# Layer 1's attention: the order of a batch's row tasks on TensorE, ScalarE and VectorE

### Which function is being tuned?

```python
scores = einsum('bghnd,bgsd->bghns', query, key) / D_HEAD ** 0.5
scores = where(mask, scores, finfo.min)
attention = softmax(scores, axis=-1)
out = einsum('bghns,bgsd->bghnd', attention, value)
x = x + tanh(g_xattn[1]) * (out.reshape(b, n, 512) @ w_out.T)
# then, on the normalized rows of x
selected = argmax(softmax(layernorm(x) @ gate_w.T + gate_b), axis=-1)   # one of 8 experts
```

### What does the change do?

On TensorE the transposes of the rows go right behind the scores, and the output product goes between the two halves of the transposes of the probabilities. On ScalarE the high part of the rows is copied one step earlier in the queue, ahead of the second exponential of the odd step (whose order of execution then has the next step's scores and transposes ahead of it), and the rows are normalized behind the second exponential of the even step and no longer between the copies of the odd one. On VectorE the low part goes ahead of the division, the first part of the choice to the end of the odd step, and its last three parts behind the residual. The one-hot is made by a tensor_tensor with a broadcast operand, where it was a tensor_scalar with a scalar from memory.

```diff
--- before.py
+++ after.py
@@ -1083,10 +1083,6 @@
                 first, second, _ = tasks1(k)
                 if 1 <= k <= QUADS1:
                     probs_copy(k - 1, 0)
-                if first is not None:
-                    rowsT_high(first)
-                if second is not None:
-                    norm_rows(second)
                 if 1 <= k <= QUADS1:
                     probs_copy(k - 1, 1)
                 if k == QUADS1 + 1:
@@ -1101,8 +1097,12 @@
                 if 1 <= k <= QUADS1:
                     act.wait_ge(o1_mm, 2 * k)
                     act.copy(rows1(k - 1), bank[6]).then_inc(o1_copy, 1)
+                if tasks1(k + 1)[0] is not None:
+                    rowsT_high(tasks1(k + 1)[0])
                 if k < QUADS1:
                     exp1(k, 1)
+                if first is not None:
+                    norm_rows(first)
                 for n in range(*EX_STEPS[k]):
                     expert_high(n)
             act.wait_ge(eb_loaded, 32)
@@ -1398,7 +1398,7 @@
                 elif part == 3:
                     done = dve.tensor_copy(idxf[:, :], idx1[:, 0:1])
                 elif part == 4:
-                    done = dve.tensor_scalar(oneh[:, b, :], iota8[:, :], idxf[:, :], None, ALU.is_equal)
+                    done = dve.tensor_tensor(oneh[:, b, :], iota8[:, :], idxf[:, :].broadcast_to([P, NE]), ALU.is_equal)
                 else:
                     done = dve.tensor_tensor(chosen[:, b + 1, :], chosen[:, b, :], oneh[:, b, :], ALU.add)
                 done.then_inc(g1_part, 1)
@@ -1470,24 +1470,23 @@
             for k in range(QUADS1 + 3):
                 first, second, third = tasks1(k)
 
-                def part(n):
+                def parts(first_part, last_part):
                     if third is not None and third < B - 2:
-                        choose(third, n)
+                        for n in range(first_part, last_part):
+                            choose(third, n)
 
                 if k < QUADS1:
                     mask_add(k, 0)
-                part(0)
+                if first is not None:
+                    rowsT_low(first)
                 if 2 <= k < QUADS1 + 2:
                     rows(k - 2)
-                part(1)
                 if k < QUADS1:
                     maxima1(k, 0)
-                part(2)
+                parts(1, 2)
                 if k < QUADS1:
                     mask_add(k, 1)
-                part(3)
-                if first is not None:
-                    rowsT_low(first)
+                parts(2, 3)
                 if k == QUADS1 + 1:
                     rowsT_low(B - 1)
                     dve.wait_ge(g1_rank, 1)
@@ -1496,12 +1495,13 @@
                     ranks(0, B - 2, bank[2][:, 0:(B - 2) * NE])
                     expert_low(24)
                     expert_low(25)
-                part(4)
                 if k < QUADS1:
                     maxima1(k, 1)
-                part(5)
                 if first is not None:
                     residual1(first)
+                parts(3, CHOICE)
+                if second is not None and second < B - 2:
+                    choose(second, 0)
                 if k == QUADS1 + 1:
                     residual1(B - 1)
             for part in range(CHOICE):
@@ -1917,21 +1917,20 @@
                 first, second, _ = tasks1(k)
                 if k < QUADS1:
                     scores(k)
+                if first is not None:
+                    rows_T(first)
                 if k >= 2:
                     rows_back(k - 2)
                 if k >= 1:
                     probs_T(k - 1, 0)
                 if first is not None:
-                    rows_T(first)
+                    rows_out(first)
                 if k >= 1:
                     probs_T(k - 1, 1)
                 if second is not None:
                     norm_T(second)
                 if k >= 1:
                     values(k - 1, 0)
-                if first is not None:
-                    rows_out(first)
-                if k >= 1:
                     values(k - 1, 1)
                 if second is not None:
                     gate1(second)
```

### Where does the old version spend its time?

How to read it: one execution, slowest core, us unless ns; L and a number is a source line. 1 busy time by engine, 2 the same in 40 slices (tenths; PEclk the granted TensorE clock), 3 DMA queues, 4 the chain that set the end, 5 groups by cost and what they waited for, 6 DMA issues and landing times.

```text
span 1099.1 us, 15737 instructions
## 1 busy us (share of the span) xinstructions
PE 1031.4 (94%) x5835; PEld 857.1 (78%) x5835; DVE 609.6 (55%) x1069; ACT 515.5 (47%) x1187; POOL 418.9 (38%) x334
## 2 busy tenths in 40 slices
PE   7999999999999999999999999989999888886498
PEld 5888788888888888888888888767878656665386
DVE  6712345555555555555555556855658578886443
ACT  4322345555555555555555545533132577775232
POOL 2400433333333333333333323536205476664254
PEclk9999989999999999999999999999999899999599
DMA  9836622222222222222222222321002111112220
GB/s 293 245 105 193 192 85 87 88 86 85 79 93 86 88 83 88 85 87 84 84 88 85 87 84 95 98 77 49 1 1 68 49 58 41 57 49 86 60 95 21
DMA packets 80698, 97.87 MB, mean 89 GB/s; under 512 B 8670, under 2 KB 43230, under 8 KB 80624
## 3 DMA queue, kind: packets, MB, share of 16 engines
q1 hardware_dynamic: 78224, 92.66, 27.2%
q0 software_dynamic: 2400, 4.21, 1.2%
HBM read 77.70 MB, written 22.81 MB: 91 GB/s over the span
## 4 chain that ended last, share of the span: by engine, by line
PE 83%; DVE 6%; ACT 3%; issue 3%; DMA 2%; POOL 2%; SPq 0%; POOLq 0%; DVEq 0%; ACTq 0%
PE PS L438 23%; PE PS L439 23%; PE PS L440 23%; PE PS L1687 5%; PE PS L1999 4%; PE PS L1582 1%; DVE work L1436 1%; ACT work L1066 1%; PE PS L1874 1%; DVE max L1443 1%; PE PS L1861 1%; POOL work L792 1%; PE PS L1912 1%; PE PS L1978 1%; DVE arena L1261 1%
## 5 line engine op out<-in xcount | busy, mean ns | idle before, releaser
L438 PE MATMUL PS<-arena 128*128 128x512 f32 (+1 forms) x1016 | 375.4, 370 | 16.2 <-DVE arena L1150 7.6
L440 PE MATMUL PS<-arena 128*128 128x512 f32 (+1 forms) x1016 | 370.9, 365 | 0.0
L439 PE MATMUL PS<-arena 128*128 128x512 f32 (+1 forms) x1000 | 364.9, 365 | 0.0
L730 POOL TENSOR_TENSOR work<-work,rinv 128x1024 f32<-128x1024 f32 x64 | 121.3, 1896 | 339.3 <-DVE rinv L1252 339.3
L438 PEld LDWEIGHTS PS<-arena 128*128 128x128 f32 x1016 | 193.4, 190 | 54.3 <-issue 10.6
L440 PEld LDWEIGHTS PS<-arena 128*128 128x128 f32 x1016 | 193.1, 190 | 31.2
L439 PEld LDWEIGHTS PS<-arena 128*128 128x128 f32 x1000 | 190.6, 191 | 28.3
L940 ACT ACTIVATE work<-PS,nmax 128x256 f32<-128x256 f32 x256 | 119.2, 471 | 68.3 <-DVE nmax L1236 68.3
L1236 DVE TENSOR_REDUCE nmax<-PS 128x2 f32<-128x512 f32 x128 | 87.7, 686 | 78.6 <-PE PS L440 78.6
L933 ACT CAST arena_end<-PS 128x512 fp32r<-128x512 f32 x64 | 37.5, 586 | 179.8 <-PE PS L440 179.8
L438 PE MATMUL PS<-arena,arena_end 128*128 128x512 f32 x264 | 108.8, 412 | 2.2 <-DVE arena_end L1245 1.5
(11 more groups left out here) (171 smaller groups left out, 1342.2 us busy)
## 6 DMA issues: line engine op xcount, KB each, us to landing
arena<-Kscr SPq DMA_DIRECT2D x64, 256.0 KB, 3.0
arena<-Vscr SPq DMA_DIRECT2D x64, 256.0 KB, 2.7
raw<-in_Wq SPq DMA_DIRECT2D x32, 256.0 KB, 3.6
Kscr<-arena SPq DMA_DIRECT2D x32, 256.0 KB, 2.8
Vscr<-arena SPq DMA_DIRECT2D x32, 256.0 KB, 2.9
raw<-in_Wo SPq DMA_DIRECT2D x32, 256.0 KB, 3.6
raw<-in_expertT SPq DMA_DIRECT2D x32, 256.0 KB, 2.8
XR<-XW SPq DMA_DIRECT2D x8, 257.0 KB, 3.8
```

Source lines behind the costliest of these rows:

```text
L438: pe.matmul(acc, w[0], m[0], start=first, stop=False)
L439: pe.matmul(acc, w[0], m[1], start=False, stop=False)
L440: return pe.matmul(acc, w[1], m[0], start=False, stop=last)
L730: pool.tensor_tensor(pr, pr, rinv[:, c % 2, :].unsqueeze(2).broadcast_to([P, QUAD, KEYS]), ALU.mult).then_inc(p_norm, 1)
```

### How fast was the old version?

| | |
|---|---|
| time, median of 3 runs | 1099.95 us (1098.48 to 1100.78) |
| the profiled execution's own time | 1100.93 us |
| its span in the trace | 1099.1 us |
| share of the span, PE / DVE / ACT / POOL | 94% / 55% / 47% / 38% |
| 920 to 940 us: busy of 20 us, PE / DVE / ACT / POOL | 17.80 / 17.01 / 14.21 / 13.50 us |
| the same stretch: granted clock of PE | 1.00 |
| an addition of the mask, or the maxima, of one half (DVE) | 1.2 us |
| a subtraction of the maxima of one half (POOL) | 1.90 us |
| an exponential of one half (ACT) | 1.06 us |
| the two copies of one half's transposed probabilities (ACT) | 1.06 us |

### What was predicted before the run?

No engine was taken as full: four engines hand one tile round, 16.23 us a batch. Gains of 2.4 us from six and a half batches and 0.6 at the stage's end gave 1099.95 - 3.0 = 1097.0 us, range 1094.3 to 1100.4.

### Did it help?

Faster: a run takes 0.61% less time than it did.

The kernel with the change takes 1092.37 us (median of 5 runs, 1091.01 to 1095.76), before 1099.95; the ratio is 0.9939 with a 95% interval of 0.9926 to 0.9953.

What follows compares the result with a forecast made beforehand.

Steps and rivals of the forecast that it cites:

- The even step's queue should run without a hole, about 8.0 us: TensorE, even step: scores 0.9, transposes 1.0, first half 1.0, output product 2.8, second half 1.0, values 1.3, with handovers about 8.0 us.
- The one-hot shrinks to about 0.15 us and goes behind the maxima: VectorE: the one-hot's 0.97 us, which ended together with a GpSimd operation, shrinks to about 0.15 and goes behind the maxima.
- The second exponential starts 9.35 us after the scores: Even step: second maxima end and the second exponential starts about 9.35 us after the scores, where it was 10.28.
- From there to the next batch's scores 6.5 us: ScalarE: normalized rows (0.83 us) now stand behind the exponential, so exponential to next scores takes about 6.5 us, before 5.95.
- the size per batch and its count: A two-step batch takes about 9.35 + 6.5 = 15.85 us, 0.38 less; six and a half batches give 2.4 us.
- the end of the stage: Residual of batch 6 ready earlier, GpSimd's power on the chain to the last expert chunks: an estimated 0.6 us gained.
- The strongest way to the other side: Normalized rows await bias, or earlier row transposes delay second exponential; ScalarE loses 0.83 us or more per batch: about 1103 us.

### Why was the prediction wrong in its size?

The forecast was 1097.0 us in a range of 1094.3 to 1100.4; the kernel took 1092.37. The direction was right, the gain of 7.6 us was two and a half times the 3.0 forecast.

**The main cause of the gain** is that both ways to the even step's second exponential became shorter. ScalarE starts it when GpSimd has subtracted the second maxima, which VectorE must find first, and when ScalarE has copied out the values' product, which stands ahead of it in its queue and which TensorE must make first. TensorE's way is shorter because the product of a batch's rows with the output weights (12 matmuls, 2.8 us) now runs while ScalarE copies the transposed probabilities; TensorE used to stand for 1.03 us there, with the product behind. VectorE's way is shorter because the last parts of the expert's choice, the one-hot with its 0.97 us among them, now stand behind the second maxima. The traces, in us for one batch:

| kernel | subtraction ends | copy starts | exponential starts | from there to the next batch |
|---|---|---|---|---|
| before | 10.06 | 9.80 | 10.28 | 5.95 |
| before, only the end of the choice moved behind the maxima | 9.52 | 10.14 | 10.63 | 5.94 |
| after, the end of the choice back ahead of the maxima | 10.23 | 8.38 | 10.26 | 6.31 |
| after, the output product back between the values' halves | 9.11 | 9.50 | 9.98 | 7.21 |
| after, the normalized rows back between ScalarE's copies | 9.11 | 8.39 | 9.14 | 5.94 |
| after | 9.10 | 8.39 | 9.13 | 6.32 |

The first three columns count from the even step's scores. The exponential starts either 0.03 us behind the end of the subtraction or 0.48 to 0.49 behind the start of the copy, whichever is later. Before, the two were 0.2 us apart, so one way shortened alone gives almost nothing: with only the choice moved in the kernel before it was 0.3% slower (1102.5 us), and with the end of the choice put back in the kernel after the gain was gone (1100.35 us). With the product alone put back the kernel took 1108.3 us (1105.0 in the profiled execution), and a batch 17.2 us instead of 15.45; there the residual, and with it the bias of the normalized rows, is late as well. The product's new place needs VectorE's low part of the rows early: with the low part alone put back behind the second addition of the mask the kernel took 1114.6 us, and TensorE waited 2.98 us for it. With the product late, the low part early or late made no difference (1108.3 and 1108.9 us). So the effects don't add up, and no share of the 7.6 us can be given to each. The earlier transposes of the rows, their earlier high part and the earlier first part of the choice were never put back alone; what they give is not shown.

**"The even step's queue should run without a hole, about 8.0 us": right in the number, wrong in what made the hole before.** It took 8.17 us. The forecast had TensorE wait in the kernel before until VectorE's split of the rows was ready. The product started 6.13 us after the scores there, and 5.85 in the kernel after with the product alone put back, where the split is done sooner: that wait was worth about 0.3 us. With the product's new place as well the step fell by another 1.19 us, from 9.36 to 8.17, and there the wait was for ScalarE's copies.

**"The one-hot shrinks to about 0.15 us and goes behind the maxima": right in the number, open in the reason.** It took 0.17 us. The new form of the instruction has no part in it: alone in the kernel before it still took 0.97 us, ending with GpSimd's subtraction, and the kernel stayed at 1099.4 us; the old form at the new place took 0.25 us and the kernel 1092.2. The page "SBUF — State Buffer" of the Trainium skill, section "Who interferes with whom", says that a VectorE instruction with two SBUF inputs contends with a GpSimd instruction that reads SBUF. The trace agrees: the tensor_tensor of 0.97 us that ended at 934.02 ran beside a GpSimd subtraction that ended at 934.00.

**"The second exponential starts 9.35 us after the scores": too late by 0.22.** It started at 9.13, where it was 10.28. VectorE ended the second maxima 7.13 us after the scores, where it had taken 8.09, close to what the forecast had. What the forecast left out is ScalarE's copy of the values' product: before, the exponential started 0.22 us behind the end of the subtraction, with that copy ahead of it, and after only 0.03.

**"From there to the next batch's scores 6.5 us": too long by 0.18.** It took 6.32, where it was 5.95. ScalarE's queue did hand part back, as forecast. With the normalized rows at their old place again it took 5.94 us, a batch 15.08 and the kernel 1090.3 us, so their place costs 0.37 us a batch, where the forecast had 0.55.

**The step that failed is the size per batch and its count.** The batch was forecast as a small difference of two large terms, 9.35 + 6.5 us, 0.38 us less than before. They measured 9.13 and 6.32; both errors of 0.2 us fell the same way and doubled the gain to 0.78. Six and a half batches at 0.78 us would have given 5.1 us where 2.4 were forecast. The rest, about 2.5 us, is the end of the stage, forecast at 0.6. The last even step that has scores has only 0.23 us handed back behind it, and gained 1.5 us by itself (9.64 to 8.18); the last even step of all, without scores, gained 2.38. Measured from the scores of the first even step with row tasks to the last scores, the kernel after takes 5.5 us less, and behind them 1.9 less. Why the very last step gained more than the others no run isolates; the traces show that its transposes of the rows started 4.84 us behind the gate product before and 1.41 us after.

**The strongest way to the other side**, the normalized rows waiting for their bias, did not happen: in the kernel after they follow the exponential at once (it runs from 933.43 to 934.49, they start at 934.40). It is real, though. With the output product late, they waited 0.78 us for the bias, and it was part of the odd step's 7.82 us. The other half of that rival, the earlier row transposes holding up an exponential, did happen: the odd step's second exponential started 0.90 us behind the end of its subtraction (0.04 before), as ScalarE made the rows' high part first. It still started 2.08 us after the even step's scores, where it was 2.16, and no run shows whether it costs time.

### What carries over to other kernels?

Where an engine waits in each round for another to empty its buffer, look for independent work whose operands can be made ready before that wait, and move both together: the work into the hole and its operand's maker ahead. Where two ways end at one instruction, write down when each arrives: shortening one alone is worth nothing beyond the distance to the other. Judge such moves as a set. When the forecast is the difference of a gain and a cost per round, an error of 0.2 us in each is as large as the answer, so the range should be that error times the rounds, and the last rounds, which lack some of the work, are counted by themselves.

### What did the runs show of the hardware?

A VectorE operation on 8 elements a partition took 0.97 us where it started about 1 us before the end of a GpSimd subtraction, and 0.17 us (tensor_tensor) or 0.25 (tensor_scalar) at the later place. Both forms took 0.97 us at the early place. With the end of the choice put back in the kernel after it started 0.66 us before the subtraction's end and took 0.68.

With the low part put back alone, TensorE waited 2.88 to 2.99 us for it in the even steps. Three of six even steps then had a mean granted clock of 0.86 to 0.87, with matmuls of the product starting 0.43 us apart instead of 0.23 (the lower of the two levels, 1.2 GHz), and took 12.6 us instead of 11.07; the three others kept 1.00. The length of one wait does not decide it in these runs: with waits of 2.53 to 2.55 us (end of the choice back) one of four odd steps had 0.83, and with waits of 1.41 and 1.96 us two steps of one execution had 0.79 and 0.71, while another kernel with the same waits kept 1.00 in all of them.
